# A decoder layer on eight cores: a new order of calls on every engine, and ternary weights by sign

## The diff under test

- The calls of all four compute engines are put in another order.
- The weights of the second group arrive by two half loads with a semaphore each, and its projection goes by halves of the inner dimension.
- The scores of a tile wait for the exponentials of that tile in the step before, not for both tiles. The decays count in halves.
- A mean magnitude is one product of two columns, with 1/(HID*FF) in the ones matrix.
- For the first ternary weight, rounding on ScalarE and clipping on VectorE become one Sign on ScalarE, with a bias that takes the rounding constant off again. For the second one, scaling goes from ScalarE to GpSimd, half of it takes a Sign, and the other half is rounded and clipped.
- VectorE reads both halves of the transposed activations. Eight filler products (`FILL[2]`) are gone.

```diff
+FILL = (30, 6, 20)
...
         PB = ctx.enter_context(nc.psum_tensor("PB", [P, 2, 512], f32))
         PC = ctx.enter_context(nc.psum_tensor("PC", [P, 2, 512], f32))
         mx = PB[:, 1, L:L + LT * REP]
-        totals = [PB[:, 1, L + 8:L + 9], PC[:, 1, 0:1]]
+        totals = [PB[:, 1, L + 8:L + 10], PC[:, 1, 0:2]]
         PD = ctx.enter_context(nc.psum_tensor("PD", [P, 2, 512], f32))
...
                 nc.gpsimd.tensor_scalar(centre[:, 0], ident[:, :], -1.0 / HID, None, ALU.add).then_inc(centre_ready, 1)
                 nc.gpsimd.memset(centre[:, 1], -1.0 / HID).then_inc(centre_ready, 1)
-            def round_second(h):
-
-                pool.wait_ge(w2_scaled, h + 1)
-                pool.wait_ge(ternary_ready, 2)
+            def scale_second(h):
+
+                pool.wait_ge(winv_ready, 2)
+                pool.wait_ge(gated_ready, 1)
                 half = slice(h * FC // 2, (h + 1) * FC // 2)
-                nc.gpsimd.tensor_scalar(w2q[:, half], pr_sb[:, half], -ROUND, 1.0, ALU.add, ALU.mult)\
+                nc.gpsimd.tensor_scalar(pr_sb[:, half], pr_sb[:, half], winv[:, 1:2], ROUND, ALU.mult, ALU.add)\
+                    .then_inc(w2_scaled, 1)
+
+            def round_second():
+
+                pool.wait_ge(w2_scaled, 2)
+                nc.gpsimd.tensor_scalar(w2q[:, FC // 2:], pr_sb[:, FC // 2:], -ROUND, 1.0, ALU.add, ALU.mult)\
                     .then_inc(w2_rounded, 1)
...
+            normalize(0, 0)
+            normalize(0, 1)
             high_weights(4)
             low_weights(4)
-            normalize(0, 0)
-            normalize(0, 1)
             high_weights(5)
...
-            round_second(0)
-            round_second(1)
+            sum_states(pool, 1)
+            scale_second(0)
+            scale_second(1)
+            round_second()
         @block.scalar
...
-                    last.then_inc(exp_done, 1)
+                else:
+                    last.then_inc(exp_done[t], 1)
...
-                w, q, rows = ((fc_sb, w1r, HC // 2), (pr_sb, w2q, FC // 2))[k]
+                w, q, rows = ((fc_sb, w1_abs, HC // 2), (pr_sb, w2q, FC // 2))[k]
                 half = slice(h * rows, (h + 1) * rows)
                 nc.scalar.activation(q[:, half], w[:, half], ACT.Abs, accum_out=asum[:, k, h:h + 1])\
...
+                act.wait_ge(eps_ready, 3)
                 act.wait_ge(w1_scaled, 1)
-                nc.scalar.activation(w1r[:, :, halves[h]], fc_sb[:, :, halves[h]], ACT.Copy, bias=-ROUND)\
-                    .then_inc(w1_rounded, 1)
-
-            def scale_second(h):
-
-                act.wait_ge(winv_ready, 2)
-                half = slice(h * FC // 2, (h + 1) * FC // 2)
-                nc.scalar.activation(pr_sb[:, half], pr_sb[:, half], ACT.Copy, bias=ROUND, scale=winv[:, 1:2])\
-                    .then_inc(w2_scaled, 1)
+                nc.scalar.activation(w1q[:, :, halves[h]], fc_sb[:, :, halves[h]], ACT.Sign, bias=unround[:, :])\
+                    .then_inc(w1_ternary, 1)
+
+            def sign_second():
+
+                act.wait_ge(w2_scaled, 1)
+                nc.scalar.activation(w2q[:, 0:FC // 2], pr_sb[:, 0:FC // 2], ACT.Sign, bias=unround[:, :])\
+                    .then_inc(w2_ternary[0], 1)
...
-
-            def take_act_T():
-                act.wait_ge(act_T_done, 1)
-                nc.scalar.activation(act_qT[:, 0:FC // 2].rearrange("p c n -> p (c n)"),
-                                     PA[:, 1, :].bitcast(f16)[:, 0:FF // 2], ACT.Copy, bias=-COUNT)\
-                    .then_inc(act_qT_ready[0], 1)
...
+            squares(1, 1)
             take_qT(0)
             silu_decay()
             silu_log1p()
-            squares(1, 1)
+            log_norms(1)
+            inverse_norms(1)
             silu_sigmoid()
             exp_A()
-            log_norms(1)
-            inverse_norms(1)
             take_qkv(2)
             scale_k(1)
-            squares(2, 0)
             exponentials(0, 0)
             exponentials(0, 1)
+            squares(2, 0)
             softplus_parts(0)
             softplus_parts(1)
             squares(2, 1)
+            take_qT(2)
             log_norms(2)
+            softplus_exp()
...
-            decay(7, 0)
-            decay(7, 2)
             take_late_attn()
             take_pT(7, 1)
             take_pT(7, 0)
-            scale_first()
-            round_first(0)
+            decay(7, 0)
+            decay(7, 2)
+            sum_magnitudes(1, 1)
             take_last_attn(0)
             take_last_attn(1)
-            sum_magnitudes(1, 0)
-            sum_magnitudes(1, 1)
+            scale_first()
             rstd_of(0, 0)
             rstd_of(0, 1)
-            round_first(1)
             gate_exps()
             gate_log1p()
             gate_sigmoid()
-            scale_second(0)
+            sign_first(0)
             first_parts(0)
             first_parts(1)
-            scale_second(1)
+            sign_first(1)
+            sign_second()
             rstd_of(1, 0)
-            scale_x2()
             square_half(0)
             square_half(1)
+            scale_x2()
             round_half()
-            take_act_T()
+            rstd_of(2, 0, last_eps)
             act.wait_ge(last_eps_ready, 1)
-            rstd_of(2, 0, last_eps)
         @block.vector
         def _(dve):
             nc.vector.memset(warm[:, :], 0.0).then_inc(warm_ready, 1)
             nc.vector.memset(eps_rms[:, :], RMS_EPS).then_inc(eps_ready, 1)
             nc.vector.memset(eps_ln[:, :], LN_EPS).then_inc(eps_ready, 1)
-            nc.vector.memset(ones[:, :], 1.0).then_inc(ones_ready, 1)
+            nc.vector.memset(unround[:, :], -ROUND).then_inc(eps_ready, 1)
+            nc.vector.memset(ones[:, :], 1.0 / (HID * FF)).then_inc(ones_ready, 1)
...
             def magnitude_of(k):
                 dve.wait_ge(abs_summed, k + 1)
-                nc.vector.tensor_scalar(wscale[:, k:k + 1], totals[k], 1.0 / (HID * FF), Q_EPS,
-                                        ALU.mult, ALU.max).then_inc(wscale_ready, 1)
+                nc.vector.tensor_scalar(wscale[:, k:k + 1], totals[k][:, 0:1], totals[k][:, 1:2], Q_EPS,
+                                        ALU.add, ALU.max).then_inc(wscale_ready, 1)
                 dve.wait_ge(wscale_ready, k + 1)
                 nc.vector.reciprocal(winv[:, k:k + 1], wscale[:, k:k + 1]).then_inc(winv_ready, 1)
...
-            def clip_first(h):
-
-                dve.wait_ge(w1_rounded, h + 1)
-                nc.vector.tensor_scalar(w1q[:, :, halves[h]], w1r[:, :, halves[h]], -1.0, 1.0, ALU.max, ALU.min)\
-                    .then_inc(ternary_ready, 1)
-
             def clip_second():
-                dve.wait_ge(w2_rounded, 2)
-                nc.vector.tensor_scalar(w2q, w2q, -1.0, 1.0, ALU.max, ALU.min).then_inc(ternary_ready, 1)
+                dve.wait_ge(w2_rounded, 1)
+                rest = w2q[:, FC // 2:]
+                nc.vector.tensor_scalar(rest, rest, -1.0, 1.0, ALU.max, ALU.min).then_inc(w2_ternary[1], 1)
...
             def invert_sums(s):
-                dve.wait_ge(exp_done, s + 1)
+                for t in range(LT):
+                    dve.wait_ge(exp_done[t], s + 1)
                 nc.vector.reciprocal(rsinv[:, s % 2], rowsum[:, s % 2]).then_inc(rsinv_ready, 1)
...
-            def take_act_T():
-                dve.wait_ge(act_T_done, 2)
-                nc.vector.tensor_scalar(act_qT[:, FC // 2:].rearrange("p c n -> p (c n)"),
-                                        PB[:, 0, :].bitcast(f16)[:, 0:FF // 2], -COUNT, None, ALU.add)\
-                    .then_inc(act_qT_ready[1], 1)
+            def take_act_T(h):
+                dve.wait_ge(act_T_done, h + 1)
+                rows = slice(h * FC // 2, (h + 1) * FC // 2)
+                nc.vector.tensor_scalar(act_qT[:, rows].rearrange("p c n -> p (c n)"),
+                                        (PA[:, 1, :], PB[:, 0, :])[h].bitcast(f16)[:, 0:FF // 2], -COUNT, None,
+                                        ALU.add).then_inc(act_qT_ready[h], 1)
...
             take_qkv(0)
-            norm_weights()
             add_tap(0, 0)
             add_tap(1, 0)
             add_tap(0, 1)
+            take_k(0)
             add_tap(0, 2)
-            take_k(0)
             add_tap(0, 3)
             add_tap(1, 1)
+            norm_weights()
             add_tap(1, 2)
+            take_qkv(1)
             add_tap(1, 3)
             silu_magnitude()
             take_kT(0)
-            take_qkv(1)
             low_xT()
             silu_exponent()
+            row_max(0)
             silu(0)
+            negate_max(0)
             silu(1)
-            row_max(0)
-            negate_max(0)
+            take_qkv(2)
             take_xdbl()
+            take_kT(1)
             take_first_qT()
-            take_kT(1)
+            invert_sums(0)
             negate_A()
-            invert_sums(0)
-            take_qkv(2)
             row_max(1)
+            take_pT(0)
+            negate_max(1)
```

(230 more changed lines are left out.)

18 lines of the change are left out of this document (8 added, 10 removed).

## The program it belongs to

```python
# attention, 16 query heads on 8 key/value heads of 128, sequence 256
q, k = rms_norm(q, q_norm_w), rms_norm(k, k_norm_w)
scores = where(mask, -inf, q @ k.T * scale)
x = layernorm(x + (softmax(scores) @ v) @ Wo.T)
# selective scan over the 256 steps, gated by x
state = state * exp(dt * A) + (dt * u) * B_t
y = sum(state * C_t) + D * u
x = layernorm(x + y * silu(x))
# feed forward, ternary weights and 8-bit activations
scale = max(mean(abs(w)), 1e-5)
w_q = scale * clip(round(w / scale), -1, 1)
h = relu(x @ w1_q) ** 2
h = round(h / max(h) * 255) / 255 * max(h)
x = layernorm(x + h @ w2_q)
```

## The kernel as it stood

| | |
|---|---|
| device time, median of 3 | 112.16 us (111.91 to 113.41) |
| the profiled execution: its time, its span | 112.04 us, 110.3 us |
| spans of the eight cores | 109.2 to 110.3 us |
| granted TensorE clock, mean by core | 0.991 to 1.000 of full speed |
| busy TensorE, VectorE, ScalarE, GpSimd | 100.3, 90.7, 90.4, 51.1 us |
| on the chain that ended last | TensorE 58%, VectorE 24%, ScalarE 5% |
| last output projection ends, last instruction | about 94.4 us, 108.2 us from the start |

### Its profile

How to read it: one execution, slowest core, us unless ns; L and a number is a source line. 1 busy time by engine, 2 the same in 40 slices (tenths; PEclk the granted TensorE clock), 3 DMA queues, 4 the chain that set the end, 5 groups by cost and what they waited for, 6 DMA issues and landing times.

```text
span 110.3 us, 1788 instructions; the slowest of 8 cores (109.2 to 110.3 us)
## 1 busy us (share of the span) xinstructions
PE 100.3 (91%) x511; PEld 72.4 (66%) x511; DVE 90.7 (82%) x166; ACT 90.4 (82%) x289; POOL 51.1 (46%) x65
## 2 busy tenths in 40 slices
PE   5999989989979998998999998999999999989650
PEld 5745437466738766847866865897677788877520
DVE  0006997898998999796999999999999998888941
ACT  4009849996989999999999999997999799888720
POOL 7005150897149409979816213803794342407000
PEclk9999999999999999999999999999999999999996
DMA  2997960291468945999750000000000000000001
GB/s 50 263 272 257 311 196 10 39 293 61 114 103 222 279 188 222 336 351 369 294 199 6 0 0 0 0 0 6 0 0 3 0 0 0 6 0 3 0 0 48
DMA packets 3548, 12.41 MB, mean 113 GB/s; under 512 B 426, under 2 KB 594, under 8 KB 3410
## 3 DMA queue, kind: packets, MB, share of 16 engines
q1 hardware_dynamic: 3538, 12.29, 36.1%
HBM read 12.13 MB, written 0.16 MB: 111 GB/s over the span
## 4 chain that ended last, share of the span: by engine, by line
PE 58%; DVE 24%; issue 7%; ACT 5%; DMA 3%; DVEq 0%; ACTq 0%
PE PA L1513 13%; PE PC L1452 10%; PE PD L1493 7%; PE PA L1397 6%; DVE st L997 6%; PE PA L1385 4%; PE PA L1408 4%; DMA xw<-in_x_w_first 3%; DVE PB L955 3%; PE PD L1476 3%; DVE A L1029 2%; PE PB L1430 2%; DVE dBu L354 2%; PE PD L1488 2%; DVE kT L950 1%
## 5 line engine op out<-in xcount | busy, mean ns | idle before, releaser
L997 DVE TENSOR_TENSOR_SCAN st<-dA,dBu 128x1024 f32<-128x1024 f32 x8 | 19.6, 2452 | 0.1
L630 ACT ACTIVATE probs<-PC,nbias,rinv 128x256 f32<-128x256 f32 x32 | 17.6, 563 | 0.3 <-DVE nbias L961 0.2
L1452 PE MATMUL PC<-kT,qT 128*128 128x256 f32 x64 | 15.7, 386 | 2.4 <-issue 1.1
L1452 PEld LDWEIGHTS PC<-kT,qT 128*128 128x128 f32 x64 | 11.6, 190 | 7.8 <-issue 5.2
L505 POOL TENSOR_SCALAR probs<-probs,rsinv 128x256 f32<-128x256 f32 x24 | 12.0, 519 | 8.6 <-DVE rsinv L1113 8.6
L515 POOL TENSOR_TENSOR y_acc<-y_acc,prod 128x512 f32<-128x512 f32 x6 | 10.6, 1772 | 10.6 <-DVE prod L1008 10.6
L569 ACT ACTIVATE square<-qkv 128x128 bf16<-128x128 f32 x48 | 14.2, 297 | 1.1 <-DVE qkv L914 0.9
L1513 PE MATMUL PA<-wo_sb,attnT 128*128 128x256 f32 x64 | 14.8, 379 | 0.0
L1493 PE MATMUL PD<-pT,qkv 128*128 128x512 f32 x28 | 13.3, 598 | 0.7 <-DVE pT L983 0.7
L645 ACT ACTIVATE dA<-dt,A 128x255 f32<-128x255 f32 x32 | 13.9, 504 | 0.0
L1513 PEld LDWEIGHTS PA<-wo_sb,attnT 128*128 128x128 f32 x64 | 11.8, 190 | 1.9 <-issue 0.5
(11 more groups left out here) (181 smaller groups left out, 220.0 us busy)
## 6 DMA issues: line engine op xcount, KB each, us to landing
w_sb<-in_w_qkvT SPq DMA_DIRECT2D x7, 512.0 KB, 7.6
b_all<-b_scratch SPq DMA_DIRECT2D x4, 512.0 KB, 10.8
wo_sb<-in_w_oT SPq DMA_DIRECT2D x1, 2048.0 KB, 18.9
c_all<-c_scratch SPq DMA_DIRECT2D x4, 256.0 KB, 11.7
w_sb<-in_c_fc SPq DMA_DIRECT2D x2, 512.0 KB, 18.7
w_sb<-in_c_projT SPq DMA_DIRECT2D x2, 512.0 KB, 6.2
xw<-in_x_w_first SPq DMA_DIRECT2D x2, 384.0 KB, 4.5
par<-in_params_ctx SPq DMA_DIRECT2D x1, 322.5 KB, 6.6
```

Source lines behind the costliest of these rows:

```text
L630: last = nc.scalar.activation(probs[:, s % 2, t, j], PC[:, t, j * L:(j + 1) * L], ACT.Exp, bias=nbias[:, s % 2, k:k + 1], scale=rinv[:, s ...
L997: nc.vector.tensor_tensor_scan(st[:, :, :].rearrange("p n l -> p (n l)"), dA[:, k % 2].rearrange("p n l -> p (n l)"), dBu[:, k % 2].rearra ...
L1452: nc.tensor.matmul(PC[:, t, j * L:(j + 1) * L], qT[:, j * L + t * P:j * L + (t + 1) * P], kT[:, :], start=(j == 0), stop=False, skip_group ...
```

## Forecast, written ahead of the run

In the middle, TensorE, VectorE and ScalarE were taken to bound the kernel together. From 112.16 us, 1.5 us of waits won and 0.3 us of tail lost gave 110.96, said as 110.9 us, range 109.1 to 112.8 us.

## Measured

Change in run time: +5.8%.

The changed kernel takes 118.73 us (median of 5 runs, 118.47 to 119.24) against 112.16 us (111.81 to 113.41). The ratio is 1.058, with a 95% interval of 1.0544 to 1.0616: slower by 6.6 us. I had forecast 110.9 us.

The account below looks back on a forecast made before the run.

Parts of the forecast that it names:

- TensorE's waits before scores and products with v, 3.1 us: Attention part: reordered calls attack TensorE's waits of 1.1 + 0.8 + 0.7 + 0.5 us; half, 1.5 us, counted as lasting.
- The limit is shared between full engines: Mid-kernel, 60 to 70 us: VectorE (9.90 of 10 us) and ScalarE (9.77) as full as TensorE (9.65), limiting the gain.
- the way to the other side: New order makes VectorE or ScalarE hold up TensorE elsewhere; no wait won, tail costs 0.8 us: 113.0 us, no own chance.
- The tail costs 0.3 us: Behind the gate: ScalarE's third pass, 1.1 us, ends the second half's rounding 0.8 us later; 0.3 us reaches the end.

## Looking back

### Why the prediction was wrong

The main cause of the 6.6 us is the new order of calls in the attention part. With the old order there and all else of the change kept, the kernel took 114.55 us instead of 118.73, so that order costs about 4.2 us. The part of it that is traced to single calls comes from VectorE and GpSimd calls that block each other at their new places. What remains is 2.4 us of the tail.

1. **TensorE's waits before scores and products with v, 3.1 us, go away, and half of it lasts, 1.5 us.** This is the step that failed. The waits aimed at mostly went: that for kT is gone and that for pT fell from 0.7 to 0.2 us. But new ones came, 3.1 us alone for the probabilities that GpSimd normalises, and the way from the first scores to the end of the output projection grew from 77.4 to 80.8 us. So the term was not 1.5 us won but 3.4 us lost. I had looked at what each wait was for, and taken every call to last as long at its new place as at its old one.

2. **What was missing: VectorE and GpSimd exclude each other, so a call's place sets its length.** At its new place VectorE's pass that normalises k met GpSimd's 2.38 us subtraction for the low weight parts, and took 1.92 us instead of 0.47. With that subtraction cut to 32 columns for the two last groups, it took 0.47 us, and the kernel 117.1 us: 1.5 us of the attention part's 3.4. The other way round, GpSimd's normalisation of four tiles, 1.9 us undisturbed, took 3.86 us once VectorE's scan of 2.27 us began 0.4 us behind it, and TensorE waited 1.48 us for it. With the reciprocal that this normalisation needs moved ahead of a dBu product and a copy (and another dBu product moved too, which by the timeline won nothing), it ended 0.7 us earlier, and the kernel took 118.0 us, 0.7 us less, with runs that spread over 1.4 us. The Trainium skill, "SBUF — State Buffer", section "Who interferes with whom", says that GpSimd shares one pair of ports with VectorE, that a VectorE instruction with two SBUF inputs contends with a GpSimd one that reads SBUF, that a tensor_scalar can contend too when it runs in a two-port mode, and that the second to issue fully blocks. The traces agree. The pass over k is a tensor_scalar within SBUF, and it was blocked as said above. The scan has two inputs: beside an addition of 1.27 us that started 0.05 us ahead of it, it took 3.36 us, and with the last decay put back it started 0.05 us ahead itself and took 2.29 us, the addition took 3.32 us, and the kernel was no faster (119.0 us). About 1.2 us of the attention part (3.4 - 1.5 - 0.7, if the two add up) is not traced to single calls, and its cause stays open.

3. **The limit is shared between full engines.** Right, but read too kindly. VectorE was busy 9.90 of 10 us from 60 to 70 us, and I took that as work that could be moved about. A longer call on such an engine has no gap to go into. I did name a hold-up by full engines as the way to the other side, at 113.0 us, just outside my own range; the kernel came 5.7 us above that, by a mechanism that I did not name.

4. **The tail costs 0.3 us, since ScalarE has one more pass over 128x1024 and the second half's rounding ends 0.8 us later.** Near in size: from the gated product to the down projection the cores at full clock need 6.93 us instead of 6.76, 0.17 us more. The delay that I gave for it was overrated: that rounding ends 6.11 us behind the start of the gated product instead of 5.79, 0.32 us later. What I left out is the stretch ahead of it. From the output projection to the gated product it grew from 4.08 to 5.74 us. The largest piece, 0.95 us, is VectorE's backlog: it came to the first moment of the first norm (mean and variance of one tile) 0.82 us ahead of the projection's end before, and 0.13 us behind it now, straight from the last scan and its sums. With the old order of the attention part it came 0.6 us earlier again, and so did the gated product. Another 0.6 us lie between the two moments, where the sum of the first states now stands beside GpSimd's last addition and takes 1.02 us instead of 0.29; back at its old place it gave 0.45 us.

5. **The eight filler products that were removed.** Not in my sum at all: I put them at nothing. TensorE now stood idle for 1.6 us ahead of the first norm, since VectorE came late, and for 1.1 us ahead of the gated product, where the eight had stood; before, it was 0.4 us at the second place and none at the first. The granted clock of three cores then fell to 0.5, the 1.2 GHz level, and the up projection took 3.77 us on core 5 instead of 2.58 at full clock. With 54 fillers for 30 at the first place and 16 at the second all cores stayed at 0.99 or more, and the kernel took 117.71 us: 1.0 us. Whether the eight alone would have done that was not run. The Trainium skill, "TensorE: Matmul & The Clock Gate", section "What's actually happening", has two levels of the clock, set by how busy TensorE has been. The trace agrees with the two levels: core 5 is at 0.50 from 103 to 108 us and at 1.00 from 109 us on.

The parts add up, roughly: 3.4 us of attention, 1.7 behind it, 1.0 of clock and 0.2 of the last stretch are 6.3 of 6.6 us. The old order of the attention part wins more than its own 3.1 us because 0.6 us of the stretch behind it and part of the clock's share hang on it.

### What to carry to other kernels

When calls are put in a new order, don't carry their old lengths along: list which VectorE calls with two SBUF inputs (here scans and products), and which scalings within SBUF (here the pass over k), will run beside a GpSimd call, and give the one that starts second the rest of the first one's time on top of its own. Look at the maximum of a group beside its median (276 and 1724 ns here), since such a wait is counted as busy and shows in no list of waits. When a call is moved out of the way, see whether the call ahead of it takes over the wait: here one normalisation got 1 us shorter and ended no earlier. A filler product that looks useless can keep the clock of what follows, so check TensorE's idle time ahead of the last products when one is taken out, or when another engine will come later.

### What the runs showed of the hardware that I had not expected

- A blocked call shows as a long one. VectorE's two passes over k showed 1.92 us of busy time for 0.47 us of work, and the first of them ended with GpSimd's subtraction. The row maxima just ahead of them, which VectorE reads from PSUM, overlapped the same subtraction and kept to 1.22 us.
- Which of two calls is stretched depends on which starts first, by as little as 0.05 us: a scan of 2.29 us and an addition of 1.27 us side by side read 3.36 and 1.27, or 2.29 and 3.32.
- The drop of the clock comes in steps that cost the same on each core: from the gated product to the down projection 6.9 us, 8.0 us or 9.1 us, and nothing between, in the same run on different cores. The idle times of TensorE ahead of it were the same on core 0, which kept its clock (span 115.0 us), and on core 5, which did not (117.1 us).
